# Layer 0 feed-forward: routing placed behind the logits on VectorE, second query stack and bias additions placed behind the routing on GpSimd

## The edit

On VectorE `sparsemax(m)` moves from the end of step 10 to step 9, right behind `logits(m)`. On GpSimd `add_bias(m, 0)` moves from step 7, and `add_bias(m, 1)` from step 10, to step 11, behind `stack_queries(n, 1)`; ahead of that stack there is a new wait until the routing of this sequence is done (`hw_done`). The epilogue is unchanged.

```diff
@@ VectorE, batch
                     if i == 9:
                         if tails:
                             logits(m)
+                            sparsemax(m)
@@ VectorE, batch
                     if i == 8:
                         if heads:
                             rotate_queries(n, 1)
-                    if i == 10:
-                        if tails:
-                            sparsemax(m)
@@ GpSimd, batch
                             split_late(1)
-                        if tails:
-                            add_bias(m, 0)
                     if i == 8:
                         if tails:
                             x1_low(m, 0)
                             x1_low(m, 1)
-                    if i == 10:
-                        if tails:
+                    if i == 11:
+                        if tails:
+                            wait(pool, hw_done, m + 1)
+                        if heads:
+                            stack_queries(n, 1)
+                        if tails:
+                            add_bias(m, 0)
                             add_bias(m, 1)
-                    if i == 11:
-                        if heads:
-                            stack_queries(n, 1)
                         if first:
                             split_late(2)
```

More of the change, by code:

```diff
@@ L1120, in batch @@
                             x1_low(m, 1)
-                    if i == 10:
+                    if i == 11:
                         if tails:
-                            add_bias(m, 1)
-                    if i == 11:
+                            wait(pool, hw_done, m + 1)
                         if heads:
                             stack_queries(n, 1)
+                        if tails:
+                            add_bias(m, 0)
+                            add_bias(m, 1)
                         if first:
```

## The program it belongs to

```python
x = layernorm(x + attention0(x, Wq, Wk, Wv, Wo))        # 32 query heads of 16, 8 key heads, causal
logits  = einsum("bsd,ed->bse", x, W_router) + b_router # 8 experts
weights = sparsemax(logits)                             # sort, cumulative sum, threshold, clip
h       = einsum("bsd,edr->bser", x, lora_A)            # rank 16 per expert
x = layernorm(x + x @ W_base.T + b_base
                + einsum("bser,bse,ero->bso", h, weights, lora_B))
```

## Where the time went without the edit

| what | value |
|---|---|
| median of the three runs | 2285.19 us |
| the profiled execution, its own time | 2290.57 us |
| the same execution, span of its profile | 2288.8 us |
| mean granted TensorE clock | 0.975 |
| TensorE matmul busy | 2166.9 us (95%) |
| VectorE busy | 1541.4 us (67%) |
| ScalarE busy | 1097.3 us (48%) |
| GpSimd busy | 791.1 us (35%) |
| one round of layer 0, from 278.00 to 344.60 us: TensorE busy | 61.06 us of 66.60 us |

### One profiled run, no edit

How to read it: one execution, slowest core, us unless ns; L and a number is a source line. 1 busy time by engine, 2 the same in 40 slices (tenths; PEclk the granted TensorE clock), 3 DMA queues, 4 the chain that set the end, 5 groups by cost and what they waited for, 6 DMA issues and landing times. The chain is left out here.

```text
span 2288.8 us, 45032 instructions
## 1 busy us (share of the span) xinstructions
PE 2166.9 (95%) x14656; PEld 1898.8 (83%) x14656; DVE 1541.4 (67%) x4834; ACT 1097.3 (48%) x2782; POOL 791.1 (35%) x620
## 2 busy tenths in 40 slices
PE   5799999988799999999999999999999998999998
PEld 4576777666689999999999999999999996888886
DVE  4366666665477777777777777778777896333336
ACT  4767877776244444544444444444445434222222
POOL 1544334341243433434434334434335334111011
PEclk7899999999799999999999999999999999999999
DMA  2101111112520000100100000000000000000001
GB/s 87 56 1 48 46 46 46 37 38 73 211 79 0 20 28 0 46 0 0 46 0 18 27 0 18 27 0 18 27 0 18 0 0 28 19 28 28 18 18 73
DMA packets 19832, 73.05 MB, mean 32 GB/s; under 512 B 2624, under 2 KB 3136, under 8 KB 17600
## 3 DMA queue, kind: packets, MB, share of 16 engines
q1 hardware_dynamic: 19776, 72.36, 8.9%
HBM read 55.57 MB, written 16.78 MB: 32 GB/s over the span
## 5 line engine op out<-in xcount | busy, mean ns | idle before, releaser
L1440 ACT ACTIVATE a_q_hi<-kept_rows 128x512 fp32r<-128x512 f32 x128 | 81.2, 635 | 403.3 <-POOL kept_rows L1242 401.2
L823 DVE CUSTOM_DVE_ANT_0 l_p<-l_bank,kept_mask 128x256 f32<-128x256 f32 (+1 forms) x512 | 151.9, 353 | 162.4 <-issue 93.0
L1427 ACT ACTIVATE kept_rows<-kept_rows,a_nmax 128x128 f32<-128x128 f32 (+1 forms) x512 | 226.9, 445 | 65.4 <-DVE a_nmax L1514 63.9
L25 PE MATMUL a_bank<-a_XT_lo,a_Wq_hi 128*128 (+1 forms) x896 | 254.0, 284 | 0.0
L24 PE MATMUL a_bank<-a_XT_hi,a_Wq_hi 128*128 (+1 forms) x896 | 254.0, 284 | 0.0
L26 PE MATMUL a_bank<-a_XT_hi,a_Wq_lo 128*128 (+1 forms) x896 | 254.0, 284 | 0.0
L1242 POOL TENSOR_TENSOR kept_rows<-kept_rows,a_tmp 128x512 f32<-128x512 f32 x127 | 164.3, 1294 | 191.8 <-DVE a_tmp L1534 191.8
L24 PE MATMUL a_bank<-a_Wo_hi,a_o_hi 128*128 128x512 f32 x512 | 205.8, 402 | 1.1 <-DVE a_o_lo L1492 1.1
L1640 POOL TENSOR_TENSOR a_k<-a_k,a_tmp 128x256 f32<-128x256 f32 x64 | 47.1, 736 | 452.8 <-DVE a_tmp L1534 452.8
L26 PE MATMUL a_bank<-a_Wo_hi,a_o_lo 128*128 128x512 f32 x512 | 200.1, 391 | 0.0
L25 PE MATMUL a_bank<-a_Wo_lo,a_o_hi 128*128 128x512 f32 x512 | 199.7, 390 | 0.0
(11 more groups left out here) (268 smaller groups left out, 6648.3 us busy)
## 6 DMA issues: line engine op xcount, KB each, us to landing
kept_stage<-w_attn SPq DMA_DIRECT2D x7, 1536.0 KB, 6.0
kept_stage<-w_attn SPq DMA_DIRECT2D x8, 1024.0 KB, 4.8
kept_raw<-w_ffn SPq DMA_DIRECT2D x8, 513.0 KB, 3.5
kept_rows<-xT SPq DMA_DIRECT2D x8, 512.0 KB, 6.1
l_X<-x SPq DMA_DIRECT2D x8, 512.0 KB, 4.2
x<-l_X SPq DMA_DIRECT2D x16, 256.0 KB, 2.0
x2T_hi<-kept_stage SPq DMA_DIRECT2D x8, 512.0 KB, 5.1
x2T_lo<-kept_stage SPq DMA_DIRECT2D x8, 512.0 KB, 5.8
```

The lines of the kernel that those rows point to most:

```text
L25: pe.matmul(out, w[0], x[1], start=False, stop=False)
L823: dve.tensor_tensor_reduce(t, src, msk, -SCALE, BIG, ALU.add, ALU.min, nmax[:, st, j:j + 1]).then_inc(masked, 1)
L1427: act.activation(t, t, ACT.Exp, bias=nmax[:, j:j + 1], scale=-1.0, accum_out=rsum[:, j:j + 1]).then_inc(exp_done, 1)
```

## Measured

Faster: a run takes 1.2% less time than it did.

With the change the kernel took 2257.94 us, the median of four runs (2256.57 to 2260.62), beside 2284.88 us before (2284.13 to 2286.05). The ratio is 0.9883 with a 95% interval of 0.9866 to 0.9900: about 27 us less.

A forecast was written before the change was run, and what follows sets the result against it. TensorE was taken to bound layer 0; wait 3.2 plus clock 1.7 minus new waits 0.3 gave 4.6 us in each of six rounds, about 28 us less, so 2257 us, range 2247 to 2268.

The forecast's parts named there:

- The collision holds the routing up: Routing on VectorE: its tiny operations collide with GpSimd's query stack, one taking 2.26 us instead of about 0.17.
- The routing was also late because of its place: Routing on VectorE: it starts only at step 10, though its logits stand at 282.00.
- The wait of 3.23 us goes: TensorE ahead of the transpose of weighted expert outputs: routing ends near 285.0, TensorE arrives at 289.9, so no wait.
- The clock gives back 1.7 us a round: TensorE behind the idle stretch: clock no longer falls to a mean of 0.57 for 4 us, giving back 1.7 us.
- New small waits of 0.3 us a round: Each round with the stack: 0.3 us taken off the gain for new small waits.
- Six rounds gain alike: Each of the six rounds with the stack gains 4.6 us, about 28 us; round 7 and the epilogue gain nothing.

## Looking back

### Why the prediction was right

The prediction, 2257 us with a range of 2247 to 2268, was made for the cause that the runs showed. The main cause of the measured 27 us: the small routing operations of VectorE no longer meet GpSimd's long operations, the query stack above all, so TensorE no longer waits for the routing (17.5 us over six rounds before), and its clock no longer falls behind these waits. With GpSimd's part of the change alone (it waits for the routing before it stacks) the kernel took 2261.4 us; with the whole change but that one wait it took 2295.0 us, against 2284 before and 2258 with it.

- *The collision holds the routing up.* Right. With the routing moved on VectorE alone, three operations of about 0.17 us took 2.29, 1.15 and 2.03 us, each ending within 0.04 us of the end of a GpSimd operation. The prediction named one of the two holders only: of 4.8 us of holding in its round, the stack caused 2.7 us and the split of the next input on GpSimd 2.0 us. The change frees the routing of both, as the stack and that split now come behind it. The Trainium skill, page "SBUF — State Buffer", section "Who interferes with whom", has this as an exclusive lock between VectorE and GpSimd, taken by a VectorE operation with two SBUF inputs (against a GpSimd operation that reads SBUF) or in a two-port mode, and held for the whole instruction. The trace agrees: tensor_tensor and tensor_scalar operations from SBUF were held (up to 2.29 us), while the tensor_reduce took 0.17 us inside a GpSimd operation, and so did the addition that makes the logits, one of whose inputs is in PSUM (0.17 us at 282.00, inside GpSimd's bias addition from 281.61 to 282.90). Which mode the tensor_scalar ran in, no run shows.
- *The routing was also late because of its place.* The prediction named this as a second reason. This step was weak: GpSimd's part alone, with the routing still a step later, removed the wait as fully. The place gave 0.5 to 0.7 us in each of five rounds and at most 3.5 us in all, and without the quiet GpSimd it made the kernel 9 us slower, as the next score mask stands behind the routing.
- *The wait of 3.23 us goes.* Right: the transpose starts 3.4 us sooner behind the logits, without a wait.
- *The clock gives back 1.7 us a round.* Right in kind; the size came near by luck. The prediction took 0.43 times a window of 4 us in one round. In that round the work of the slow stretch took 3.48 us (294.28 to 297.76), and with the wait filled by throwaway matmuls, at a clock of 1.00, the same work took 1.98 us (284.14 to 286.12): 1.5 us, of which 1.4 reached the end of the round. That is less than 1.7. But in two of the six rounds the clock was low for 6.8 us instead of 3.4, and the filling gave 2.3 and 2.6 us there; in the sixth round it had not fallen at all. The five rounds together gave 9.0 us in the profiles and 8.0 us by the measured times, beside six times 1.7, which is 10.2.
- *New small waits of 0.3 us a round.* They did not come; the stack and both biases end at 278.05, and the residual addition that needs a bias starts at 279.02.
- *Six rounds gain alike.* Wrong, and here luck closed the sum. Five rounds gained 4.8 to 6.1 us and the sixth 1 us: it has no further input to split on GpSimd, so only two routing operations were held in it (0.83 and 2.25 us) and not three, the wait was 1.2 us and the clock did not fall behind it. With the change the clock fell later in that round, for 3.4 us. The trace before had the sum of TensorE's six waits for the routing, 17.5 us, which is less than six times 3.23 us; it was not held against the estimate. Waits 17.5 and clock 9.0 make 26.5 us, near the measured 27; the prediction had 19.4, 10.2 and -1.8, which is 27.7. Two terms were too large and the third took off what did not come. Without the two rounds with the longer slow stretch it would have been about 25 us. What decides whether the clock is low for 3.4 or for 6.8 us, nothing was run to tell.

### What to carry to other kernels

A chain of tiny dependent VectorE operations from SBUF should run while GpSimd is quiet: each tensor_tensor or tensor_scalar link can be held for the rest of a GpSimd operation, so a routing of 3.0 us took 8.2 us. The sign in a profile is an operation far longer than its twins, whose end falls on the end of a GpSimd operation; a wait on the engine with slack is then the cure, not an earlier place for the chain, which also delays what is queued behind it. Where TensorE's clock falls behind a wait, count the slow stretch too, and look at every round before multiplying: of six rounds, three had a slow stretch of 3.4 us, two of 6.8 us and one had none.

### What was not expected of the hardware

Throwing 78 extra matmuls into the waits made the kernel faster by 6.4 us, because the granted clock stayed at 1.00 where it had fallen to a mean of 0.57. The fall came with every wait of 3.2 to 4.2 us, either during the wait or up to 1.3 us behind it, and not with the one wait of 1.2 us for the routing. The length of the wait alone does not decide it: with the change the clock fell once behind a wait of 1.33 us, in a round where it had not fallen behind the same wait of 1.33 us before. The Trainium skill, page "TensorE: Matmul & The Clock Gate", Part 1, says that the clock is set by how busy TensorE has been recently, at 1.2 or 2.4 GHz; the filled wait agrees.

The order of two engines' work was worth less than its overlap: with one order on every engine the kernel took 2257.9 us with the wait on GpSimd and 2295.0 us without it.
